# Layer 0's expert routing moved into the linear attention loop, one block behind

## The diff under test

`phase_route` and `token_statistics` (for this layer) are gone. Their work is in `phase_a`: while block s is computed, block s-1 is routed. The logits are computed token-major directly; the two experts are chosen by two maxima over the eight logits, with ties settled by an order number, instead of by comparing all pairs; the normalised rows for the table are made by ScalarE. `places` takes five products for each block in place of fourteen. The expert weights are loaded one piece each block and split after the loop. GpSimd's sends share its queue with the low parts of ctx. After the loop come block 15's routing, the tables and the padding as before.

```diff
+                def route_normalise(n, par):          # ACT
+                    act.wait_ge(m["shifted"], n + 1)
+                    act.wait_ge(m["xr_free"], n + 1)
+                    for t in range(TPS):
+                        ins = act.activation(xr[:, par, t, :], g.x[:, n * TPS + t, :], ACT.Identity,
+                                             bias=shift[:, t:t + 1], scale=rstd[:, TPS + t:TPS + t + 1])
...
+                pool.sem_inc(m["fenced"], 1)
+                for s in range(3):
+                    ctx_low(s, s % 2)
+                pool.sem_inc(m["xr_free"], 2)
+                send(0, 0, 0)
+                ctx_low(3, 1)
+                with pool.Fori(0, NS // 2 - 2) as j:
+                    for u in range(2):
+                        send(2 * j + 1 + u, 1 - u, j + 1)
+                        ctx_low(2 * j + 4 + u, u)
...
                 # ACT, body of block s
+                    if not first:
+                        route_normalise(s - 1, 1 - par)
                     if not last:
                         x_high(s + 1)
+                    if not first:
+                        route_transposed(s - 1)
+                    if not last:
                         queries(s + 1, range(NC // 2))
...
                 # DVE, body of block s
+                    aggregate(first, last)
+                    roots(s + 1, rooted(first, last))
+                    if not first:
+                        route_shift()
                     if not last:
-                        aggregate(s + 1)
                         normalise(s + 1)
...
+                    if not first:
+                        choose(s - 1)
                     dve.wait_ge(wo_done, s + 1)
                     xs = g.x[:, bass.ds(s * TPS, TPS), :].rearrange("p t d -> p (t d)")
                     dve.tensor_tensor(xs, ps_wo[:], xs, ALU.add).then_inc(x1_done, 1)
                     dve.wait_ge(x1_done, s + 1)
-                    for t in range(TPS):
-                        dve.bn_stats(g.stats[:, s * TPS + t, :], g.x[:, s * TPS + t, :])
+                    if not first:
+                        slots(s - 1, 1 - par)
+                    stats_of_sum(s)
...
+                def choose(n):                        # 14 operations on 128x32, each but the last waits for the one before
+                    dve.tensor_tensor(lg[:], ps_lg[...], rb[:], ALU.add).then_inc(rt, 1)
+                    dve.tensor_reduce(best[:], lg[:], AX, ALU.max).then_inc(rt, 1)
+                    dve.tensor_tensor(eq[:], lg[:], bc(best[:]), ALU.is_equal).then_inc(rt, 1)
+                    dve.tensor_tensor(eq[:], eq[:], order[:], ALU.mult).then_inc(rt, 1)
+                    dve.tensor_reduce(first_of[:], eq[:], AX, ALU.max).then_inc(rt, 1)
+                    dve.tensor_tensor(picked[:, :, 0, :], order[:], bc(first_of[:]), ALU.is_equal).then_inc(rt, 1)
+                    dve.scalar_tensor_tensor(out=low[:], in0=picked[:, :, 0, :], scalar=-BIG, in1=lg[:], ...)
...
                 # PE, body of block s
                     if not last:
                         x_transposes(s + 1)
+                    if not first:
+                        route_transposes(s - 1, 1 - par)
...
                     pe.wait_ge(att_ready, 2 * s + 2)
+                    if not first:
+                        route_logits(s - 1)
...
                     ins.then_inc(wo_done, 1)
+                    if not first:
+                        places(s - 1)
...
+                def route_logits(n):
+                    pe.wait_ge(m["xrT_ready"], n + 1)
+                    for t in range(TPS):
+                        ins = pe.matmul(ps_lg[:, t * E:(t + 1) * E], xrT[:, t * P:(t + 1) * P], rw[:], start=True, stop=True)
+                    ins.then_inc(m["lg_done"], 1)
...
                 # program
-                token_statistics(nc, g, "b")
-                with ExitStack() as weights:
-                    g.w = ExpertWeights(nc, weights)
-                    phase_route(nc, g)
-                    phase_experts(nc, g, lambda ctx, pool: g.k.prepare(nc, g, ctx, pool))
+            phase_experts(nc, g, lambda ctx, pool: g.k.prepare(nc, g, ctx, pool))
```

More of the change, by code:

```diff
@@ L167, in supertiles, with since @@
     body(NS - 1, 1, False, True)
+DF = 512
+FC = DF // P
+TOP = 2
+SL = 2 * P
+ROOM = NTOK + SL
+SPARE = E * ROOM
+SLOTS_T = TOP * NTOK // SL + E
+NROWS = SPARE + E * SL
+def since(i, n):
+    return not isinstance(i, int) or i >= n
 def phase_a(nc, g):
@@ L199, in phase_a, with rooted @@
             "kv_ready", "out_done", "norm", "att_ready", "t_done", "aT_ready", "wo_done", "x1_done"))
+        m = {n: new_sem("r_" + n) for n in (
+            "loaded", "consts", "masked", "prepared", "bn", "shifted", "xr_free", "xr_ready", "xrt_done", "xrT_ready", "lg_done", "rt",
+            "gt", "chosen_ready", "pos_done", "slots_ready", "fenced", "exp_ready", "tb", "padded", "w_loaded", "w_hi")}
+        sent = [new_sem(f"r_sent{i}") for i in range(2)]
+        RT, SENT, CONSTS = 16, 16 * TPS * TOP, 9
+        BIG = 3e38
+        NEW, OLD, BOTH = slice(0, TPS), slice(TPS, 2 * TPS), slice(0, 2 * TPS)
+        def rooted(first, last):
+            return NEW if first else OLD if last else BOTH
         with nc.Block() as block:
@@ L210, in _, with load_w1, load_w2, weights @@
                 load(0, 0)
+                sp.dma_start(rw[:], g.d["rw"]).then_inc(m["loaded"], 16)
+                sp.dma_start(rb[:], g.d["rb"]).then_inc(m["loaded"], 16)
+                sp.wait_ge(m["consts"], CONSTS)
+                for i in range(E * SL // P):
+                    sp.dma_start(g.x_slots[SPARE + i * P:SPARE + (i + 1) * P, :], zeros[:]).then_inc(m["padded"], 16)
+                def load_w1(e):
+                    sp.dma_start(g.w.w1[:, bass.ds(e * DF, DF)], g.d["w1"][bass.ds(e, 1)].rearrange("e p f -> p (e f)")
+                                 ).then_inc(m["w_loaded"], 16)
+                def load_w2(e):
+                    sp.dma_start(g.w.w2[:, bass.ds(e * FC * D, FC * D)].rearrange("p (c d) -> p c d", d=D),
+                                 g.d["w2"][bass.ds(e, 1)].rearrange("e (c p) d -> p (e c) d", p=P)
+                                 ).then_inc(m["w_loaded"], 16)
+                def weights(s, par, first):
+                    if first:
+                        load_w1(0)
+                        load_w2(0)
+                        sp.dma_start(g.w.b1[:], g.d["b1"]).then_inc(m["w_loaded"], 16)
+                        sp.dma_start(g.w.b2[:], g.d["b2"].partition_broadcast(P)).then_inc(m["w_loaded"], 16)
+                    elif par:
+                        load_w1((s + 1) // 2)
+                    else:
+                        load_w2(s // 2)
                 def body(s, par, first, last):
@@ L219, in body @@
                     load(s + 1, 1 - par)
+                    weights(s, par, first)
                 supertiles(sp, body)
+                sp.wait_ge(m["tb"], 1)
+                for e in range(E):
+                    row = nc.values_load(pad_i[0:1, e:e + 1], engines=[mybir.EngineType.SP], min_val=0,
+                                         max_val=SPARE - SL)
+                    for i in range(SL // P):
+                        sp.dma_start(g.x_slots[bass.ds(row + i * P, P), :], zeros[:]).then_inc(m["padded"], 16)
+                sp.wait_ge(m["padded"], 2 * E * SL // P * 16)
             @block.gpsimd
@@ L229, in _ @@
                 pool.wait_ge(ones_set, 3)
[L230 to L235, removed]
+                pool.memset(tri_f[:], 1.0).then_inc(m["consts"], 1)
+                pool.memset(ones[:], 1.0).then_inc(m["consts"], 1)
@@ new lines, in send @@
+                def send(n, par, round):
+                    if since(n, 1):
+                        pool.wait_ge(sent[1 - par], SENT * round)
+                        pool.sem_inc(m["xr_free"], 1)
+                    pool.wait_ge(m["slots_ready"], n + 1)
+                    pool.wait_ge(m["fenced"], n + 1)
+                    pool.tensor_tensor(fence[:], nil[:], nil[:], ALU.add).then_inc(m["fenced"], 1)
+                    for t in range(TPS):
+                        for i in range(TOP):
+                            pool.indirect_dma_start(g.x_slots, bass.IndirectOffsetOnAxis(ap=slot_i[:, par, t, i:i + 1],
+                                                                                         axis=0),
+                                                    xr[:, par, t, :], None).then_inc(sent[par], 16)
@@ new lines, in _ @@
+                pool.sem_inc(m["fenced"], 1)
[8 more added lines that the diff above has]
+                        ctx_low(2 * j + 4 + u, u)
+                for n in range(NS - 3, NS):
+                    send(n, n % 2, (n - 1) // 2 + 1)
@@ L237, in _ @@
+                for par in range(2):
+                    pool.wait_ge(sent[par], SENT * NS // 2)
             @block.scalar
@@ L264, in _ @@
                 ctx_high(0, 0)
[L265 removed]
+                root_of(0, NEW)
                 x_high(0)
```

(212 more changed lines are left out.)

443 lines of the change are left out of this document (107 added, 336 removed).

## What the kernel has to compute

```python
x = x + linear_attention(layernorm(x), ctx, ctx)      # 16 heads, 32 features, chunks of 64 tokens
x = x + ffn(layernorm(x))
x = x + softmax_attention(layernorm(x), ctx, ctx, mask)
x = x + shared_and_routed_ffn(layernorm(x))

def ffn(x):
    logits = x @ router_w + router_b                  # (tokens, 8)
    topk_scores, topk_idx = top_k(logits, 2)          # ties: the lower index
    gates = softmax(topk_scores)
    return sum_i gates[i] * (relu(x @ W1[idx_i] + b1[idx_i]) @ W2[idx_i] + b2[idx_i])
```

## The kernel as it stood

| | before |
|---|---|
| runs | 2017.5 us median (2008.87 to 2017.52) |
| profiled execution | 2014.5 us, span 2012.8 us |
| TensorE (PE) busy | 1545.2 us, 77% |
| VectorE (DVE) busy | 1256.4 us, 62% |
| ScalarE (ACT) busy | 767.3 us, 38% |
| GpSimd (POOL) busy | 445.4 us, 22% |
| sum into x of the last block of `phase_a` ends | about 273.6 us |
| first load of `phase_experts` issued | 472.35 us |

### One profiled run, no edit

How to read it: one execution, slowest core, us unless ns; L and a number is a source line. 1 busy time by engine, 2 the same in 40 slices (tenths; PEclk the granted TensorE clock), 3 DMA queues, 4 the chain that set the end, 5 groups by cost and what they waited for, 6 DMA issues and landing times. The chain is left out here.

```text
span 2012.8 us, 54933 instructions
## 1 busy us (share of the span) xinstructions
PE 1545.2 (77%) x20878; PEld 1197.2 (59%) x20879; DVE 1256.4 (62%) x3872; ACT 767.3 (38%) x1402; POOL 445.4 (22%) x455
## 2 busy tenths in 40 slices
PE   5999965535898992676767677777778499999998
PEld 4777743314898991565656566666667345555554
DVE  4666655463566663477777777777776555555554
ACT  3445421112333330344444444444444244444443
POOL 1000007777100003333333332332310000000000
PEclk9999975557899996788888888888889699999999
DMA  1111131123522225544555454555540100000000
GB/s 42 32 31 42 31 113 57 51 68 94 71 70 68 68 63 106 100 93 90 101 94 102 94 102 90 100 97 94 98 89 16 31 6 11 10 10 10 10 10 16
DMA packets 126821, 124.88 MB, mean 62 GB/s; under 512 B 14324, under 2 KB 97268, under 8 KB 126536
## 3 DMA queue, kind: packets, MB, share of 16 engines
q1 hardware_dynamic: 108968, 99.06, 22.8%
q0 software_dynamic: 9248, 19.25, 4.4%
q10 hardware_dynamic: 8448, 4.20, 0.7%
HBM read 79.25 MB, written 43.19 MB: 61 GB/s over the span
## 5 line engine op out<-in xcount | busy, mean ns | idle before, releaser
L2040 PE MATMUL d_bank<-d_prod,d_w_f 128*128 128x512 f32 x320 | 175.0, 629 | 10.7 <-DVE d_prod L1949 9.7
L1432 DVE TENSOR_TENSOR c_att<-c_bank,c_pos 32x64 f32<-32x64 f32 x512 | 128.1, 250 | 41.6 <-PE c_bank L1622 18.8
L1820 ACT ACTIVATE d_hid<-d_bank 128x512 f32<-128x512 f32 x160 | 95.0, 594 | 146.2 <-PE d_bank L2033 127.4
L1952 DVE TENSOR_TENSOR d_prod<-d_hid,d_bank 128x512 f32<-128x512 f32 x128 | 87.4, 684 | 96.3 <-ACT d_hid L1820 96.3
L977 PE MATMUL e_bank<-w_w,e_hT 128*128 x1152 | 143.1, 278 | 0.2 <-DVE e_hT L934 0.2
L1541 PEld LDWEIGHTS c_bank<-c_q_ops,c_k_ops 96*128 96x128 bf16 x4096 | 127.1, 99 | 23.1 <-issue 12.9
L934 DVE TENSOR_SCALAR e_hT<-e_bank,w_b 128x256 f32<-128x256 f32 x288 | 119.3, 477 | 34.4 <-PE e_bank L48 34.4
L46 PE MATMUL d_bank<-d_xT_h,d_w_h 128*128 128x512 f32 x192 | 140.4, 731 | 0.0
L977 PEld LDWEIGHTS e_bank<-w_w,e_hT 128*128 128x128 f32 x1152 | 137.7, 195 | 0.3 <-issue 0.3
L599 POOL DMA_INDIRECT x_slots<-r_xn,r_slot_i x128 | 128.9, 1007 | 36.7 <-issue 34.3
L1275 ACT ACTIVATE c_sc<-c_bank 128x512 f32<-128x512 f32 x128 | 76.3, 596 | 152.3 <-PE c_bank L1550 151.6
(11 more groups left out here) (361 smaller groups left out, 3828.6 us busy)
## 6 DMA issues: line engine op xcount, KB each, us to landing
c_k_ops<-c_k_parts SPq DMA_DIRECT2D x96, 256.0 KB
c_q_ops<-c_q_parts SPq DMA_DIRECT2D x96, 128.0 KB, 3.5
e_xs<-x_slots SPq DMA_DIRECT2D x72, 128.0 KB, 2.1
y_slots<-e_y SPq DMA_DIRECT2D x72, 128.0 KB, 1.9
c_k_parts<-c_k_p SPq DMA_DIRECT2D x16, 512.0 KB
a_ctx_f<-in_ctxT SPq DMA_DIRECT2D x16, 256.0 KB, 2.8
x<-in_x SPq DMA_DIRECT2D x16, 256.0 KB, 3.0
w_w<-in_w SPq DMA_DIRECT2D x16, 256.0 KB, 5.6
```

The costliest lines, as they stand in the source:

```text
L1432: ins = dve.tensor_tensor(att[k * SQ:(k + 1) * SQ, bs, t], out[:, k // 2, :, t], pos[u * SQ:(u + 1) * SQ, :, k, bs].rearrange("p t b -> p ...
L1820: act.activation(hid[:, u % 2, :], ps_h[u % 2][:], ACT.Tanh if u < SC else ACT.Gelu, scale=0.5 if u < SC else 1.0).then_inc(m["hid_ready"], 1)
L2040: pe.matmul(ps_out[par][:], w_f[:, at:at + D], prod[:, b, :], start=u == 0, stop=u == UNITS - 1).then_inc(m["prod_free"], 1)
```

## Expected

The prediction took GpSimd's sends to pace the routing stage and TensorE to bound the attention loop. Its sum was 2017.5 - 156 + 55 = 1917 us; it predicted 1915 us, range 1885 to 1955.

## Timing with the edit

New time over old: 0.9335, so faster.

The changed kernel takes 1877.5 us (median of four runs, 1876.5 to 1888.4) against 2014.8 us (2008.9 to 2017.5) before: ratio 0.9335, 95% interval 0.9291 to 0.9379. The profiled execution took 1888.4 us, its span is 1886.7 us. Two further executions of the changed kernel took 1871.9 and 1888.7 us, so one execution differs from the next by up to 17 us.

What follows compares the result with a forecast made beforehand.

Steps and rivals of the forecast that it cites:

- GpSimd paces the stage: Routing stage behind the attention loop: 128 indirect DMAs at 1.0 us and 0.3 us of issue, about 10 us per block.
- its ten microseconds for each block: Attention loop: GpSimd's send of about 10 us fits beside a 15.2 us block in which it idles 13.90 us.
- TensorE bounds the loop: Attention loop: TensorE, busy 95.3 of 100 us at full clock, sets the pace; VectorE is busy 61.5.
- VectorE's (1.4 us): Attention loop: slots and statistics stand ahead of the next block's normalisation, adding 1.4 us to each block.
- 3.7 us and 55 us in all: Attention loop: each block grows by about 3.7 us to 19 us, the whole loop by 55 us.
- TensorE term: Attention loop: four transposes, four logit products and five small products add about 2.3 us on TensorE per routed block.
- the choice can use the 3.40 us: Attention loop: the choice of experts can use the 3.40 us for which VectorE waits for the output projection.
- 42 us remain behind the loop: Behind the loop: block 15's chain, its send, tables, padding, half the weight split and barrier, about 42 of 197.8 us.
- The forecast of 12 us for the chain and 10 us for the send: Behind the loop: block 15's chain takes about 12 us and its send 10 us, with tables, padding and weight split beside it.
- a loss of TensorE's clock in the loop: Attention loop: new waits drop the granted clock to 0.50, loop grows about 250 us, time near 2110 us; slower 0.03.
- The two mis-sized terms: The attention loop's growth, forecast at 55 us, and the work left behind the loop, forecast at about 42 us.

## Review

### Why the prediction was right in direction and too careful in size

The main cause: the routing stage stood alone for 198.8 us, paced by GpSimd's 128 indirect DMAs of about 1.3 us each (1.0 us and 0.3 us of issue). Of these 198.8 us, 23 passed to the first block's slots, 170 until the last send, 6 until the first load of the experts. In the loop the sends run beside TensorE's work in an engine that had idled 13.9 of 15.2 us. After the change 31.0 us are left behind the loop, and the loop pays 38.8 us: 168 less 39 is 129 us of the 137 us that were measured. (Of the rest, the other stages took 3 us back, and 11 us lie between the profiled execution and the median.) With the sends alone held back until the loop was over and all other work left in it, the stage behind the loop was 185.1 us again and the kernel took 2055 us, 1.8% more than before. With the cheaper logits, choice and places alone, in a stage of their own, that stage shortened by only 7.3 us, though the kernel took 1971 us: the other 40 us went in stages whose work was not changed.

Point by point:

- That GpSimd paces the stage, and that its ten microseconds for each block fit beside the attention: right, by those two runs. The send of ten microseconds does not hold the loop up: behind it GpSimd still waited about 6 us for each block's slots.
- That TensorE bounds the loop, so that all its added work (2.3 us for each block) and VectorE's (1.4 us) come in series, 3.7 us and 55 us in all: this step failed, in its picture and more in the size of its TensorE term. The block grew by 2.5 us (15.2 to 17.7), the loop by 38.8 us. A block is a cycle of two halves. From the sum into x to the normalised x VectorE sets the pace, and this half grew by 1.3 us (6.15 to 7.4), close to the 1.4 us forecast. From there to the next sum TensorE's products follow one another almost without a gap, and this half grew by 1.2 us (9.2 to 10.4), where 2.3 us were forecast for TensorE: from the start of the four transposes to the next product 0.5 us pass, from the start of the logit products 0.8 us. The places run in VectorE's half, where TensorE waits anyhow. That TensorE does not bound this half is shown: doing the logit products once more in it, 1.04 us for each block, left the block at 17.5 and 17.8 us with TensorE 95.8% busy, while doing VectorE's statistics of the sum twice lengthened the block by 0.75 us at full clock. But the places are only about 0.3 us of products, so of the 1.1 us by which the TensorE term was too large at most 0.3 us is due to the half in which they lie; the rest is a size, as TensorE was busy 1.6 us longer for each block (91.2% of 17.7 us against 95.3% of 15.2 us), not 2.3. That TensorE sets the pace of the other half is read from the timeline; no run made its products there longer.
- That the choice can use the 3.40 us for which VectorE waited for the output projection: right, and just so. In the changed kernel the choice takes 3.0 us and ends 0.14 us before the sum starts. The old choice of experts, by comparing all pairs, took 3.4 us in the same place and made the block 0.2 us longer.
- That 42 us remain behind the loop: too much by 11 us. The last block's chain took 13.7 us, its send with the launch 12 us, the hand-over to the next phase 5 us. The tables and all but 1 us of the weight split lie beside the send, and the padding's last DMA is issued 2.2 us behind the send's last, inside the hand-over. The forecast of 12 us for the chain and 10 us for the send leaves 20 us for these and the barrier, though it said "beside it".
- That a loss of TensorE's clock in the loop was the strongest way to a slower kernel: it did not occur in the changed kernel, whose loop has 1.00 in every stretch from 20 to 300 us. But it is near. With VectorE's statistics of the sum done twice the granted clock fell to 0.93 to 0.97 (a mean over stretches at full and half clock), and the loop lost 21 us, 10 more than the work explains (15 blocks of 0.75); with the old choice in the loop, 0.4 us more on VectorE, blocks in stretches at 0.92 to 0.98 cost about 7 us. The kernel with 1.04 us more on TensorE in the waiting half kept 1.00. One profile of each supports this.

The two mis-sized terms, 16 us of loop and 11 us behind it, are 27 us of the 39.5 us by which the forecast of 1917 was too high (1877.5 us measured). Another 11 us lie between the profiled execution (1888.4 us) and the median of the changed kernel, and no run explains them. Without these 11 us the time would have lain inside the range that was given, 1885 to 1955 us, and that part of the miss is chance as far as is known.

What the change of the choice is worth by itself stays small: with the pairwise ranks back in the loop the block at full clock was 0.2 us longer (1891.9 us in all against 1877.5 us, the lost clock included). Whether token-major logits alone matter in the loop was not tried.

### What to carry to other kernels

A stage that is paced by one engine's queue gains little from cheaper work on the others (7 of 199 us here), and most of itself from being laid beside a loop in which that engine idles (168 of 199 us, of which the loop took 39 back). Price added work by the half of the cycle in which it lands: mark the two hand-overs of a block in the timeline, and count only what the engine that paces that half gets; a busy share of 91 or 95% does not say that the engine sets the pace of the whole cycle. Ask also of a wait that new work fills how much of it is left: here 0.14 us of 3.40 us. Judge a part of a change by the stage it touches, with the times at which stages begin and end: a total can move by 35 us for reasons of another stage.

### What was not expected of the hardware

`phase_c` (the softmax attention) has the same instructions in all these kernels (14,040 TensorE operations) and took between 808.6 and 845.3 us; where the total surprised, it was this stage. With the kernel before it is 843.4 us, with the cheaper work in the routing stage alone 808.6 us, with the logit products repeated 825.8 us. Much of the difference goes with idle time of TensorE's queue that no semaphore ends: 135.5 us in the kernel before, 98.1 us in the shortest. It is not all: with the logit products repeated this idle time is 101.7 us, and the stage took 17 us longer than the shortest. Each kernel has one profile, and executions of one kernel differ by up to 17 us, so only the shortest stands clear: its median is 46 us below that of the kernel before. One such gap of before in the timeline, in the middle of a run of equal products:

```profile
1007.70 1.40 PE L1610 MATMUL c_bank<-c_prob,k_posv 128*32 128x32 f32 x128 [1.44 <-issue]
1014.17 0.43 PE L1610 MATMUL c_bank<-c_prob,k_posv 128*32 128x32 f32 x13 [5.07 <-issue]
```

In the stretch of that gap (1009.1 to 1014.2 us) the DMA view has one packet of an instruction queue, and the data queue at two thirds of the 16 engines' time:

```profile
q1 hardware_dynamic: 383, 0.72, 67.7%
q0 software_dynamic: 90, 0.18, 11.6%
q8 instruction: 1, 0.02, 1.9%
```

The view does not say which engine's instructions these are.

Still, it looks as if TensorE waited for its next instructions behind the data, and as if the number of instructions ahead of the stage decided where such waits fall. It is argued, not shown: no run changed only the place of the code. The Trainium skill (Runtime: NRT & Kernel Launch, section "Instruction fetch mechanics") says that an engine's instructions are streamed in by its own DMA queue in blocks of 16 KiB, at a cost that is mostly hidden. The packet of 0.02 MB agrees with the size; the 5.07 us of idle time in which it lies do not look hidden.

The granted clock in the loop was the second surprise: the three kernels with 0.4 to 0.9 us more of VectorE's operations in each block had stretches of 50 us at 0.88 to 0.98 from 100 to 300 us; the changed kernel and the two with more on TensorE stayed at 1.00 from 40 to 300 us. No run tells what in VectorE's longer part brings the clock down.
